# The tail's projections over two slots, its stages from the first slot on, and its weights loaded during the last layer

### Which function is being tuned?

```python
h = _L0_tok_ref(x, ...)        # 64 images of 64x64x3: fc0, four layers of
                               #   gelu(spectral_conv(x) + 1x1 conv), then fc1, gelu, fc2
h = h + attn(layernorm(h))     # D = 64, one head, row mask from q[..., 0] and k[..., 0]
h = h + ffn(layernorm(h))      # mixture of 16 experts, the two best, then a layer norm:

def _L0_attn_ref(src, ...):
    q, k, v = src @ Wq.T + bq, src @ Wk.T + bk, src @ Wv.T + bv
    row_mask = (q[:, :, 0] != 0) & (k[:, :, 0] != 0)
    prob = softmax(where(row_mask, q @ k.T / sqrt(D), -1e9)) ; prob = where(row_mask, prob, 0)
    return (prob @ v) @ Wo.T + bo

def _L0_ffn_ref(x, ...):
    topk_vals, topk_idx = top_k(x @ gate_w + gate_b, 2)
    topk_w = softmax(topk_vals)
    h = relu(einsum('bsh,ehf->bsef', x, w1) + b1)
    y = x + sum_k topk_w * (einsum('bsef,efh->bseh', h, w2) + b2)[topk_idx]
    return (y - mean(y)) / sqrt(var(y) + 1e-5) * gamma + beta
```

### What was edited?

The tail's weights move into the space of `mixw`; their loads are issued by the tower's last layer, one in each of the passes 4 to 19, in 16 parts (w1 in four, w2 and the selector in two each). ScalarE's wait for the expert weights moves from the head of the tail to behind the first chunk's attention. The stage of q, k and v becomes two stages, one for each half of the tokens, which makes 16 stages; a stage now stands in every slot, from the first one on. The end of the chunk before moves to slots 1 and 2, and on VectorE the slot's attention stage now comes ahead of it.

```diff
-STAGES, LAG = 15, 3
+STAGES, LAG = 16, 2
...
+def tail_room(shared):
+    room, at = {}, 0
+    for name, n in (("w1_raw", E * F), ("w2_sb", E * D), ("sel_raw", E // 2 * 128), ("b2_raw", D), ("gate_sb", E), ("gateb_sb", E),
+                    ("b1_sb", E), ("attn_sb", 4 * D + 2), ("ident", 128), ("order", D), ("gb_sb", 2 * D)):
+        room[name] = shared[:, at:at + n]
+        at += n
+    return room
...
-        mixw = sb("mixw", [128, MIXS, 128])
+        mixw = shared.rearrange("p (m o) -> p m o", o=128)
...
                     if layer < LAST and 4 <= i < 4 + MIXS // 2:
                         load_mix(i - 4)
+                    if layer == LAST and 4 <= i < 4 + len(tail_loads):
+                        after(sp, pe_mix, LAYERS * (MIXS // 4))
+                        dst, src, of_attention = tail_loads[i - 4]
+                        if of_attention:
+                            sp.dma_start(dst, src).then_inc(ld_attn, 16)
+                        else:
+                            sp.dma_start(dst, src).then_inc(ld_moe, 16)
...
             load(0)
-            for dst, src in ((ident[:, :], eye), (order[:, :], column_order), (attn_sb[:, :], attn_w),
-                             (gb_sb[:, :, :], ln_gb.rearrange("(o a) d -> o a d", o=1).to_broadcast([128, 2, D]))):
-                sp.dma_start(dst, src).then_inc(ld_attn, 16)
-            for dst, src in moe_loads:
-                sp.dma_start(whole(dst), src).then_inc(ld_moe, 16)
...
-            def project(n):
-                for s in range(2):
-                    act_past(s, n, 3)
...
+            def project(n, s):
+                act_past(s, n, 3)
...
-                    if c + 1 < CHUNKS and p >= 1:
-                        attention_stage(c + 1, p - 1)
+                    if c + 1 < CHUNKS:
+                        attention_stage(c + 1, p)
...
         def _(act):
-            act.wait_ge(ld_moe, 16 * NMOE)
...
             for at in range(STAGES):
                 attention_stage(0, at)
+            act.wait_ge(ld_moe, 16 * NMOE)
...
-            def keep_k(n):
-                for s in range(2):
-                    pe_past(s, n, 4)
...
+            def keep_k(n, s):
+                pe_past(s, n, 4)
...
                     weigh(c, p)
+                    if c + 1 < CHUNKS:
+                        attention_stage(c + 1, p)
                     if p == LAG - 1 and c >= 1:
                         end_sums(c - 1)
                     if p == LAG and c >= 1:
                         end_tokens(c - 1)
-                    if c + 1 < CHUNKS and p >= 1:
-                        attention_stage(c + 1, p - 1)
```

More of the change, by code:

```diff
@@ L81, in dft_constants @@
     return (np.concatenate(parts, 1) * 0.125).astype(np.float32)
+def tail_room(shared):
[5 more added lines that the diff above has]
+    return room
 def token_tower(nc, x_rows, x_cols, dft, mix_w, conv_w, conv_b, first_w, fc0_w, fc0_spec, fc1_w, fc1_b, fc2_w, fc2_b,
-                x_dram, h_dram):
+                x_dram, h_dram, shared, tail_loads, ld_attn, ld_moe):
     f32 = mybir.dt.float32
@@ L693, in _, with attention_and_experts @@
                     keep_h(GI - 1)
-def attention_and_experts(nc, h_dram, attn_w, moe_w1, moe_b1, moe_w2, moe_b2, gate_w, gate_b, selector, eye,
-                          column_order, ln_gb, out):
+def attention_and_experts(nc, h_dram, shared, ld_attn, ld_moe, n_attn, n_moe, out):
     f32, f32r, u32 = mybir.dt.float32, mybir.dt.float32r, mybir.dt.uint32
@@ L755, in attention_and_experts @@
         squares3 = sb("squares3", [128, CT, D])
[L756 to L766, removed]
+        room = tail_room(shared)
+        attn_sb, ident, order = room["attn_sb"][0:D + 1, :], room["ident"], room["order"][0:D, :]
+        gate_sb, gateb_sb, b1_sb = room["gate_sb"], room["gateb_sb"], room["b1_sb"]
+        gb_sb = room["gb_sb"].rearrange("p (a d) -> p a d", a=2)
+        w2_sb = room["w2_sb"].rearrange("p (e d) -> p e d", e=E)
+        b2_raw = room["b2_raw"]
+        w1_raw = room["w1_raw"].rearrange("p (e f) -> p e f", e=E)
+        sel_raw = room["sel_raw"].rearrange("p (e o) -> p e o", o=128)
         w1_h = sb("w1_h", [128, E, F], f32r)
@@ L772, in attention_and_experts @@
         bank = ctx.enter_context(nc.psum_tensor("bank", [128, 8, 512], f32))
-        ld_attn, ld_moe, ld_tok = sem("ld_attn"), sem("ld_moe"), sem("ld_tok")
+        ld_tok = sem("ld_tok")
         st_out = sem("st_out")
@@ L783, in attention_and_experts @@
         tail_passed = sem("tail_passed")
-        NATTN, NMOE = 4, 7
-        moe_loads = ((gate_sb, gate_w), (gateb_sb, gate_b.to_broadcast([128, E])), (b1_sb, moe_b1), (b2_raw, moe_b2),
-                     (sel_raw, selector), (w1_raw, moe_w1), (w2_sb, moe_w2))
+        NATTN, NMOE = n_attn, n_moe
         block = ctx.enter_context(nc.Block())
@@ L916, in turn_tokens @@
                     last.then_inc(t_pe[s], 1)
-            def project(n):
-                for s in range(2):
-                    act_past(s, n, 3)
[L921 to L925, removed]
-                    else:
[L927 to L936, removed]
+            def project(n, s):
+                act_past(s, n, 3)
+                if s == 0:
+                    if n >= 2:
+                        pe.wait_ge(e_dve[1], (n - 2) * END_STEPS + 2)
+                    else:
+                        act_past(0, n, 1)
+                else:
+                    act_past(0, n, 4)
+                mm(bank[0:D, 5, :], attn_sb[:, 0:D], xt[:, COLS[s]], start=True, stop=True).then_inc(t_pe[s], 1)
+                if s == 1:
+                    dve_past(0, n, "k")
+                mm(bank[0:D, 6, :], attn_sb[:, D:2 * D], xt[:, COLS[s]], start=True, stop=True).then_inc(t_pe[s], 1)
+                act_past(1 - s, n, (3, 5)[s])
+                for t in TILES[s]:
+                    last = mm(bank[:, 7, t % HT * 66:(t % HT + 1) * 66], xt[:, tok(t)],
+                              attn_sb[:, 2 * D:3 * D + 2], start=True, stop=True, skip_group_check=True)
+                last.then_inc(t_pe[s], 1)
             def scores(n):
@@ L1062, in attention_stage @@
                     turn_tokens(n)
-                elif at == 3:
-                    project(n)
-                elif at == 4:
+                elif at in (3, 4):
+                    project(n, at - 3)
+                elif at == 5:
                     scores(n)
-                elif at == 6:
+                elif at == 7:
                     turn_probabilities(n)
-                elif at == 7:
+                elif at == 8:
                     mix_values(n)
-                elif at == 8:
+                elif at == 9:
                     project_out(n)
-                elif at == 10:
+                elif at == 11:
                     turn_normed(n)
-                elif at == 11:
+                elif at == 12:
                     gate_scores(n)
-                elif at == 13:
+                elif at == 14:
                     turn_gates(n)
-                elif at == 14:
+                elif at == 15:
                     bias_sums(n)
@@ L1141, in attention_stage @@
                     copy(n, lambda s: xt[0:D, COLS[s]], lambda s: bank[0:D, 6 + s, :], 2)
-                elif at == 3:
-                    for s in range(2):
[L1144 to L1148, removed]
+                elif at in (3, 4):
+                    s = at - 3
+                    act.wait_ge(t_pe[s], n * STEPS["pe"] + 3)
+                    act.activation(q_t[:, COLS[s]], bank[0:D, 5, :], ACT.Copy).then_inc(t_act[s], 1)
+                    act.wait_ge(t_pe[s], n * STEPS["pe"] + 5)
+                    act.activation(flat(v_sb[:, PART[s], :]), bank[:, 7, 0:HT * 66], ACT.Copy).then_inc(t_act[s], 1)
+                elif at == 6:
                     for s in range(2):
@@ L1152, in attention_stage @@
                                        scale=float(D) ** -0.5).then_inc(t_act[s], 1)
-                elif at == 6:
+                elif at == 7:
                     copy(n, lambda s: flat(prob_t[:, PART[s], :]), lambda s: bank[:, (7, 5)[s], :], 7)
-                elif at == 9:
+                elif at == 10:
                     root(n, "var2")
-                elif at == 10:
+                elif at == 11:
                     copy(n, lambda s: x_hl[n % 2][:, COLS[s]], lambda s: bank[:, (7, 5)[s], :], 10)
-                elif at == 12:
+                elif at == 13:
                     for s in range(2):
@@ L1285, in normed @@
                     done(s, dve.tensor_tensor(dst[:, PART[s], :], centred[:, PART[s], :], wide(row(s, 12)), ALU.mult), name)
-            def keep_k(n):
-                for s in range(2):
-                    pe_past(s, n, 4)
[L1290 to L1298, removed]
+            def keep_k(n, s):
+                pe_past(s, n, 4)
+                done(s, dve.tensor_copy(k_t[:, COLS[s]], bank[0:D, 6, :]), "k")
+                act_past(s, n, 5)
```

(42 more changed lines are left out.)

### What does the profiler show before the change?

One profiled execution on the slowest core, in us unless ns is written; L12 is line 12 of the kernel. 1 busy time (PEld: TensorE's weight loads), 2 busy tenths in 40 slices (PEclk: granted clock), 3 DMA queues, 4 the chain that ended last, 5 costly groups with the idle time before them and its releaser, 6 DMA issues. The chain is left out here.

```text
span 1812.0 us, 98494 instructions
## 1 busy us (share of the span) xinstructions
PE 1633.6 (90%) x44176; PEld 954.7 (53%) x44176; DVE 1076.8 (59%) x1843; ACT 714.1 (39%) x960; POOL 91.2 (5%) x76
## 2 busy tenths in 40 slices
PE   8889999997899999989999998999999956988886
PEld 6756666666455555655555556343434324544442
DVE  6357777773677778647778773333333335465554
ACT  2223333332233333223333232655556532666564
POOL 0000000000000000000000000000000010232233
PEclk9889999998999999989999998999999975999898
DMA  7046656552688888448888871555555420000000
GB/s 241 13 120 167 169 171 165 165 155 54 214 280 275 280 281 269 157 124 277 271 280 277 271 257 43 128 121 121 123 118 126 116 79 1 6 1 13 6 1 12
DMA packets 133002, 269.54 MB, mean 149 GB/s; under 512 B 30365, under 2 KB 81118, under 8 KB 132766
## 3 DMA queue, kind: packets, MB, share of 16 engines
q1 hardware_dynamic: 95254, 154.87, 33.2%
q10 hardware_dynamic: 37640, 113.18, 16.7%
HBM read 138.99 MB, written 102.76 MB: 133 GB/s over the span
## 5 line engine op out<-in xcount | busy, mean ns | idle before, releaser
L522 ACT ACTIVATE b_buf<-ps 128x1024 f32<-128x1024 f32 x256 | 262.0, 1024 | 635.6 <-PE ps L403 622.0
L637 DVE STREAM_TRANSPOSE u_sb<-ps 128x1024 f32<-128x1024 f32 x256 | 312.7, 1221 | 153.5 <-PE ps L366 153.5
L655 DVE STREAM_TRANSPOSE y_sb<-ps 128x512 f32<-128x512 f32 x378 | 248.4, 696 | 224.2 <-PE ps L418 224.2
L403 PEld LDWEIGHTS ps<-consts,u_sb 64*64 64x64 f32 x16384 | 274.0, 137 | 124.3 <-issue 124.2
L403 PE MATMUL ps<-consts,u_sb 64*64 64x64 f32 x16384 | 299.5, 222 | 10.4 <-DVE u_sb L637 5.9
L645 DVE STREAM_TRANSPOSE x_turned_g<-b_buf 128x512 f32<-128x512 f32 x384 | 242.4, 671 | 0.0
L392 PE MATMUL ps<-x_in,conv_sb 64*64 64x512 f32 x1536 | 211.1, 617 | 32.8 <-ACT b_buf L522 19.2
L366 PE MATMUL ps<-tt,consts 64*64 64x256 f32 (+1 forms) x2048 | 215.2, 440 | 10.0 <-DMA tt<-mixed 9.8
L418 PE MATMUL ps<-x_turned_g,consts 32*64 32x256 f32 x6144 | 221.1, 393 | 3.3 <-issue 1.7
L418 PEld LDWEIGHTS ps<-x_turned_g,consts 32*64 32x64 f32 x6144 | 117.2, 133 | 126.5 <-issue 108.4
L428 PEld LDWEIGHTS ps<-consts,y_sb 128*32 128x32 f32 x7560 | 88.6, 112 | 116.7 <-DVE y_sb L655 108.7
(11 more groups left out here) (152 smaller groups left out, 1331.3 us busy)
## 6 DMA issues: line engine op xcount, KB each, us to landing
x_pixels<-b_buf ACTq DMA_DIRECT2D x192, 512.0 KB
x_in<-x_pixels SPq DMA_DIRECT2D x192, 512.0 KB, 5.2
mixw<-in_mix_w SPq DMA_DIRECT2D x150, 128.0 KB
tt<-mixed SPq DMA_DIRECT2D x512, 30.0 KB
mixw<-in_mix_w ACTq DMA_DIRECT2D x10, 640.0 KB
tt<-mixed SPq DMA_DIRECT2D x268, 20.0 KB
tt<-mixed ACTq DMA_DIRECT2D x244, 20.0 KB
x_in<-in_x_cols SPq DMA_DIRECT2D x64, 64.0 KB, 2.0
```

What stands on the lines that cost most here:

```text
L403: last = mm(x_ps[x * 64:(x + 1) * 64, y, t * 64:(t + 1) * 64], u_sb[y * 64:(y + 1) * 64, t * 128 + x * 64:t * 128 + (x + 1) * 64], inv_h[y ...
L522: act.activation(b_buf[u][:, :], x_f, ACT.Gelu).then_inc(act_b, 1)
L637: dve.transpose(u_sb[:, :].rearrange("p (x o b) -> p o x b", o=C, b=2), u_ps.rearrange("p k (n o q) -> p o (k n) q", o=C, q=4)).then_inc(d ...
L655: last = dve.transpose(y_to[:, :].rearrange("p (k c q) -> p c k q", c=C, q=4)[:, n * 16:(n + 1) * 16], ps[:, banks + 4 * n:banks + 2 + 4 * ...
```

### How fast was the old version?

| | |
|---|---|
| time, median of 3 runs | 1820.73 us (1820.11 to 1821.66) |
| the profiled execution | 1813.91 us, its span 1812.0 us |
| PE (TensorE matmul) busy | 1633.6 us, 90% of the span |
| DVE (VectorE) busy | 1076.8 us, 59% |
| ACT (ScalarE) busy | 714.1 us, 39% |
| POOL (GpSimd) busy | 91.2 us, 5% |

### What was predicted before the run?

It took the tail's start to be bound by ScalarE's wait for the last weight load, and the chunks by TensorE's wait for tok_n. 1820.7 - 9.5 - 5 + 0.5 = 1806.7 us; predicted 1807, range 1801 to 1814 us.

### Faster or slower?

Run time went down by 0.76%.

| | before | after |
|---|---|---|
| time, median of 18 runs each | 1819.2 us (1808.63 to 1832.71) | 1805.92 us (1797.41 to 1816.22) |
| ratio | | 0.9924, 95% interval 0.9905 to 0.9942 |
| span of the profiled execution | 1812.0 us | 1795.5 us |
| PE busy | 1633.6 us | 1620.6 us |

The account below looks back on a forecast made before the run.

Parts of the forecast that it names:

- The first term: Tail's start: with the weights loaded in the last layer, tok_n is ready 8 to 11 us earlier, taken as 9.5 us.
- the second: Chunks: less waiting for tok_n, a filled first slot and spread work save 5 us in all.
- The step: Tail's start: ScalarE's first copy of tok_h, at 1488.56 us, waited for the last weight load; it could come about 1483.
- memsets held up by GpSimd: Tail's start: the gain of 8 to 11 us is less if GpSimd's cuts delay the memsets TensorE waits for.
- the new order on VectorE: Chunks: stage ahead of end sums wins perhaps 1.5 us of TensorE's 2.69 us wait, in two of three overlapping chunks.
- filling the first slot and spreading the work: Chunks: may save another 1 us in each of three chunks, half of it clock.
- splitting q, k, v: Chunks: wins little by itself, since TensorE ran through both halves without a noted wait up to the last group.
- The 0.5 us predicted: Last layer: price of 16 loads in passes of 5.3 us, taken as 0.5 us for all.
- SyncE's slack: Last layer's passes: about 0.5 us more of issue fits into the queue's slack of 0.7 us.

### Why was the prediction right, and where it was not?

The prediction, 1807 us from 1820.7, was a sum of three terms: 9.5 us won at the tail's start, 5 us in the chunks, 0.5 us lost to the loads in the last layer. The kernel went from 1819.2 to 1805.92 us, a ratio of 0.9924 (0.9905 to 0.9942). The first term names the main cause; the mechanism of the second was wrong.

**The main cause is the start of the tail: 11.5 us.** From the tail's first instruction to the first transpose of the normalized tokens (tok_n) the kernel took 23.43 us before and 11.93 after. With the early loads alone, and the stages as they were, this stretch took 11.94 us and the ratio was 0.9923 (0.9895 to 0.9952), that of the whole change; with the new stages alone it was 0.9989 (0.9958 to 1.0020), no difference that can be told.

The step was reasoned rightly: ScalarE's copy had waited for the last weight load, and that wait had also put GpSimd's cuts of the weights on top of VectorE's first steps. The term was sized too small by 2 us, and 1.4 of them are the start of TensorE's reordering of the tokens, which the prediction left where it was: it had waited for the last of attention's own weights, loaded at the tail's start, and afterwards waits for VectorE's memsets only. The 11.5 us split by the starts of the rows into 1.4 us at the reordering (5.65 to 4.25 us behind the iota), 5.3 us until ScalarE's copy (7.27 to 1.98 us behind the reordering's start) and 4.8 us until the transpose (10.51 to 5.70 us). With ScalarE's wait moved back alone, and the weights still loaded at the tail's start, the stretch took 13.10 us: 10.3 of the 11.5 us are the wait's, and the early loads add 1.2. But only with early loads did the whole kernel keep the gain. With the wait moved alone the tail, from its first instruction to the end, was 2.3 us shorter in the one execution profiled (336.36 to 334.04), as TensorE then took 7.5 us longer over the same work in the three chunks that follow, at a lower granted clock. With the new stages, the moved wait and late loads the ratio was 0.9965 (0.9935 to 0.9994). Why the clock fell more there is open.

The prediction allowed for memsets held up by GpSimd. That did not come about: 0.91 us for the memset of prob_bd, with or without GpSimd's cast beside it. What was held up is the cast of iota_f, 0.17 us before, 3.85 after, until GpSimd's last cut of the weights (w_l, 4.50 us) ended at 1482.61; this put VectorE's first sum of tok_h off to 1482.68, though ScalarE's first half was there at 1481.2. It cost nothing further on: the step behind the sums began 4.48 us behind the reordering's start, and 4.46 us where the cast took 0.17 us, since it needs the second half as well. The Trainium skill, "SBUF — State Buffer", section "Who interferes with whom", says that a VectorE instruction with two inputs in SBUF meets a GpSimd instruction that reads SBUF on a shared port and, where that was issued first, is blocked until it is done, that a cast can be too, and that one with at most one such input outside the two-port modes is not. The trace agrees: the pair of squares (two inputs) took 5.17 us beside the cut of 4.67 us and 0.76 us without it, the pair of centring steps (two inputs) 2.44 us beside a cast of 2.16 us and 0.75 without it, and the memsets kept their length.

**The chunks** won 4.2 us in the profiled executions (208.69 to 204.54 us from the first chunk's first down product to the fourth's), where 5 were predicted. (The parts named, 1.5 us in each of two chunks and another 1 us in three, add up to 4 or 6 us and not to 5.) The times of many executions don't confirm the gain: the early loads alone had the ratio of the whole change. And the mechanism was another. TensorE's idle time in the three chunks didn't fall but rose, by 2.5 us (25.81 to 28.28); its busy time, for the same work, fell by 6.6 us (182.88 to 176.26), as the granted clock was 1.00, 0.98 and 0.95 instead of 0.95, 0.95 and 0.93. Two steps failed:

- That the new order on VectorE wins about 1.5 us of waiting in the second and in the third chunk. TensorE's idle time rose there, from 9.37 and 9.06 us to 10.39 and 10.31, and the 0.5 and 0.7 us that these chunks won are the clock's. TensorE's wait of 2.69 us for tok_n became a wait of 2.89 us for relu, as relu stands on ScalarE behind the square root of the chunk's end, which waited 5.03 us for VectorE. The prediction named that root and took it for a part of the gain only; it took all. With the root moved behind the slot's two relus these chunks fell from 69.64 and 70.66 us to 65.04 each, and the tail from 320.88 to 308.09 us.
- That filling the first slot and spreading the work save about 1 us a chunk, half of it by the clock. In the first chunk, which has no end of a chunk before it in its slots, the clock gave all of the 3.0 us won: idle time 7.38 us before and 7.58 after, busy time 59.88 and 56.66. That splitting q, k, v wins little by itself held, apart from the clock. Before, the empty first slot and the slot of both projections took 2.52 and 9.25 us, the latter at a granted clock of 0.84; afterwards the two slots of one projection each took 5.12 us at 1.00: 1.5 us. Most of the rest is one slot late in the chunk, 5.77 us at 0.73 before and 4.55 after. In all three kernels with both projections in one slot the clock fell to 0.50 at the end of them, about 20 us into the chunk and in unbroken work, for 3.4 us or more, and the chunk took 65.93 to 68.86 us. In the four kernels with split projections it did not fall there: three took 64.24 us at 1.00 throughout, the fourth, with late loads, 65.55 us, with one fall late in the chunk. That the split is what prevents the early fall is likely, but no kernel had the split without the rest of the new stages.

**The loads** in the last layer cost 0.4 us at most: its 64 outputs took 331.42 us instead of 331.04, and 331.11 and 331.02 in two other kernels that load there. The 0.5 us predicted was of the right size, and SyncE's slack held: a middle pass with the issue of a load, 0.43 us, still took 5.3 us.

That the sum came out close is in part luck: the term of the start was 2 us too small, and the term of the chunks was nearly met by a gain of the clock in the place of the waits that it was made up of. Of the 16.5 us between the two profiled executions 1.0 lies in the tower, the part ahead of the tail, which scatters by up to 12 us between executions.

### What carries over to other kernels?

Look at the head of each engine's program for a wait on everything that is loaded: here a single wait, on an engine that needs those weights only much later, held up the tail's first steps by 10.3 us, and nearly half of the start's gain (4.8 of 11.5 us) came of ending a collision with a third engine's work that the late start had brought to the same moment. Then read the stretches that follow too: with that wait moved alone only 2.3 us of the 10.3 were left at the end of the one execution profiled, and only together with the early loads was the gain kept. When a stretch becomes shorter, split TensorE's time in it into busy and idle before naming the cause: here the chunks became shorter while TensorE waited longer in them. When an order is changed to take a wait away, follow the engine that feeds the next step as well: a short instruction that waits for a long chain (here a square root of 0.33 us) holds back all that is queued behind it, so put it as late as its reader allows.

### What did the runs show of the hardware?

- The same idle time of TensorE can cost very different clock. Behind a wait of 2.89 us the granted clock was 0.50 (1.2 GHz) as soon as the work began again, and 1.00 (2.4 GHz) after another 3.5 us; behind one of 2.88 us in a near-equal kernel it was 1.00 for 1 us of work more, and then 0.50 for some 10 us (about 1617.3 to 1627.5), nearly all of them unbroken work, 3.6 us dearer in the same two slots. In the kernel without the wait it stayed at 1.00 through three chunks (one execution).
- The clock also fell with no wait before it: in the kernel before, to 0.50 at about 1565.7 us, when TensorE had worked without a break for 6 us, and stayed there for 3.4 us. The same first chunk took 64.24 us at a granted clock of 1.00, 65.55 and 65.93 at 0.97, 67.26 at 0.95 and 68.86 at 0.93.
- A cast of 128x16 numbers on VectorE, 0.17 us long by itself, was stretched to 3.85 us by one GpSimd instruction of 4.50 us, while memsets beside GpSimd's casts kept their 0.91 us.
- Sixteen transfers of up to 256 KB, one in each pass of 5.3 us, added no more than 0.4 us to a layer whose DMA engines were busy half of the time (0.52 from 1163 to 1246 us before, 0.63 with the loads).
